# Last attention of an eight-core audio tower: compact decays, eighth power on the query matrices, convolution from PSUM

## The edit

The decays of all 8 heads go into one compact 128x128 block (head by position within a sequence of 16): GpSimd spreads the log decays, one matmul sums them, one exponential follows. A 0/1 mask per sequence and a broadcast multiply then spread them over `mt` and `pt`, so two VectorE operations stand where one stood. The levels drop from four to three; the factor (I + N^8) is multiplied into `pt` instead (`a3_p8`, `a3_pp`). The q k^T products are placed one before and one after the first level. The convolution reads the transposed input straight from PSUM, with the skip connection folded into its tap of weight. The v product is split around other work and read from PSUM without a copy, and the sigmoid comes from ScalarE instead of a reciprocal.

```diff
-            if c != 5:
+            if c not in (5, 6):
...
+        las, ec, em, dec = (big(5376 + 128 * x, 128).rearrange("p (h t) -> p h t", t=T) for x in range(4))
...
-        LEVELS = 4
...
+        SQUARINGS = 3
...
+        def same4():
+            return W("same8").unsqueeze(1).unsqueeze(3).to_broadcast([128, 4, BC, T])
+        def dec4(x):
+            return dec.rearrange("p (g x) t -> p x g t", x=2)[:, x].unsqueeze(2).to_broadcast([128, 4, BC, T])
+        def before8():
+            return W("before16").unsqueeze(1).to_broadcast([128, H, T])
...
+            mm(bank(4), sv, W("a3_v1"), True, False)
             pe.wait_ge(*done("a3_vTcopy"))
             for f in range(4):
-                last = mm(bank(4, 0, 128, rows=64), W("a3_h2", f * 64, (f + 1) * 64), vT3[:, f, :], f == 0, f == 3)
+                last = mm(bank(0, 0, 128, rows=64), W("a3_h2", f * 64, (f + 1) * 64), vT3[:, f, :], f == 0, f == 3)
             o.tell(last, "a3_h")
...
-            o.tell(mm(bank(7, 256, 264), W("incl01"), la3[:, 0, :]), "a3_cum")
+            pe.wait_ge(*done("a3_las"))
+            o.tell(mm(bank(7, 256, 384), W("after01"), las), "a3_after")
             pe.wait_ge(*done("a3_kk"))
...
-            for x in range(2):
-                for b in range(4):
-                    mm(bank(x, b * 128, (b + 1) * 128), la3[:, 0, 2 * b + x:2 * b + x + 1].to_broadcast([128, 128]), W("strict01"),
-                       True, False)
-                    last = mm(bank(x, b * 128, (b + 1) * 128), ident16[:, :], mask16[:, :], False, True)
-                o.tell(last, "a3_cex")
...
             for x in range(2):
                 by_heads(x, 5 + x, kT, "a3_g")
             pe.wait_ge(*done("a3_hsilu"))
-            mm(bank(4), sv, W("a3_v1"), True, False)
             o.tell(mm(bank(4), sh3, W("a3_h1"), False, True), "a3_v")
+            pe.wait_ge(*done("a3_qn"))
+            pe.wait_ge(*done("a3_e"))
...
+                last = nc.tensor.transpose(bank(7, g * 128, (g + 1) * 128), tile(qw, g), W("ident"))
+            o.tell(last, "a3_turnq")
...
-            def level(x, lv):
-                pe.wait_ge(*done(f"a3_n{x}", NREADY[lv]))
+            def square(x, lv):
+                pe.wait_ge(*done(f"a3_n{x}", 1 + 2 * lv))
                 pe.wait_ge(*done(f"a3_u{x}", lv + 1))
                 m = mt[x] if lv == 0 else mw[x]
                 for b in range(4):
-                    c0 = 0 if lv < 2 else 128
-                    last = mm(nu_ps(x, b)[:, c0:192], tile(m, b), nu3[x][:, b, c0:192])
-                if lv < LEVELS - 1:
+                    last = mm(nu_ps(x, b), tile(m, b), nu3[x][:, b, 0:192])
+                if lv < SQUARINGS - 1:
                     for b in range(4):
                         last = mm(bank(5 + x, b * 128, (b + 1) * 128), nu3[x][:, b, 0:128], tile(m, b))
                 o.tell(last, f"a3_lv{x}")
+            turn(0)
+            pe.wait_ge(*done("a3_qT"))
+            by_heads(1, 7, qT, "a3_gq1")
+            turn(1)
             for x in range(2):
-                turn(x)
-            pe.wait_ge(*done("a3_bias"))
-            pe.wait_ge(*done("a3_qn"))
...
-                last = nc.tensor.transpose(bank(7, g * 128, (g + 1) * 128), tile(qw, g), W("ident"))
-            o.tell(last, "a3_turnq")
-            for lv in range(LEVELS):
+                square(x, 0)
+            pe.wait_ge(*done("a3_u0", 1))
+            pe.wait_ge(*done("a3_u1", 1))
+            by_heads(0, 4, qT, "a3_gq0")
+            for lv in range(1, SQUARINGS):
                 for x in range(2):
-                    level(x, lv)
-                if lv == 0:
-                    pe.wait_ge(*done("a3_vh"))
-                    pe.wait_ge(*done("a3_qT"))
-                    for x in range(2):
-                        by_heads(x, (4, 7)[x], qT, "a3_gq")
-            pe.wait_ge(*done("a3_p", 2))
+                    square(x, lv)
             for x in range(2):
-                pe.wait_ge(*done(f"a3_u{x}", LEVELS + 1))
+                pe.wait_ge(*done(f"a3_n{x}", 2 * SQUARINGS))
+                pe.wait_ge(*done(f"a3_p{x}"))
+                for b in range(4):
+                    last = mm(bank(5 + x, b * 128, (b + 1) * 128), nu3[x][:, b, 0:128], tile(pt[x], b))
+                o.tell(last, f"a3_p8{x}")
+            for x in range(2):
+                pe.wait_ge(*done(f"a3_u{x}", SQUARINGS + 1))
+                pe.wait_ge(*done(f"a3_pp{x}"))
...
-            o.tell(A.activation(sh3, bank(4, 0, 128, rows=64), ACT.Exp, scale=-1.0), "a3_hexp")
...
-            o.tell(A.activation(la3[:, 1, :], la3[:, 1, :], ACT.Ln, scale=0.2), "a3_l2e")
+            o.step(A.activation(sh3, bank(0, 0, 128, rows=64), ACT.Exp, scale=-1.0))
+            o.tell_step(A.activation(sh3, sh3, ACT.Ln, bias=one[0:64, 0:1]), "a3_hlog")
...
+            act.wait_ge(*done("a3_after"))
+            o.tell(A.activation(ec, bank(7, 256, 384).rearrange("p (h t) -> p h t", t=T), ACT.Exp), "a3_e")
+            o.tell(A.activation(sh3, sh3, ACT.Exp, scale=-1.0), "a3_hsig")
             act.wait_ge(*done("a3_n2"))
-            o.tell(A.activation(st3[:, 26:34], st3[:, 26:34], ACT.Ln), "a3_lnn")
-            act.wait_ge(*done("a3_bias"))
-            for x in range(2):
-                act.wait_ge(*done("a3_cex", x + 1))
-                for b in range(4):
-                    last = A.activation(tile(dec[x], b), bank(x, b * 128, (b + 1) * 128), ACT.Exp,
-                                        bias=la3[:, 4, 2 * b + x:2 * b + x + 1])
-                o.tell(last, "a3_dec")
-            act.wait_ge(*done("a3_lnk"))
-            o.tell(A.activation(la3[:, 5, :], st3[:, 34:42], ACT.Exp, scale=0.5), "a3_norm")
-            act.wait_ge(*done("a3_v"))
-            o.tell(A.activation(vh3, bank(4), ACT.Copy), "a3_vh")
+            o.step(A.activation(st3[:, 26:34], st3[:, 18:26], ACT.Ln, scale=2.0 ** 20))
+            o.tell(A.activation(la3[:, 5, :], st3[:, 26:34], ACT.Exp, scale=0.5, bias=root[:, 0:1]), "a3_norm")
+            act.wait_ge(*done("a3_turnq"))
+            o.tell(A.activation(qT, h4(bank(7)), ACT.Copy), "a3_qT")
             for x in range(2):
...
                 o.tell(A.activation(nu3[x][:, :, 0:128], h4(bank(5 + x)), ACT.Copy), f"a3_n{x}")
-            act.wait_ge(*done("a3_turnq"))
-            o.tell(A.activation(qT, h4(bank(7)), ACT.Copy), "a3_qT")
-            for lv in range(LEVELS - 1):
+            for lv in range(SQUARINGS):
                 for x in range(2):
                     act.wait_ge(*done(f"a3_lv{x}", lv + 1))
-                    o.tell(A.activation(mw[x], bank(5 + x), ACT.Copy), f"a3_n{x}")
-                    if lv < 2:
-                        act.wait_ge(*done(f"a3_u{x}", lv + 2))
-                        o.tell(A.activation(kb(nu3[x][:, :, 0:128]), nu_all(x, 0, 128), ACT.Copy), f"a3_n{x}")
+                    if lv < SQUARINGS - 1:
+                        o.tell(A.activation(mw[x], bank(5 + x), ACT.Copy), f"a3_n{x}")
+                    act.wait_ge(*done(f"a3_u{x}", lv + 2))
+                    o.tell(A.activation(kb(nu3[x][:, :, 0:128]), nu_all(x, 0, 128), ACT.Copy), f"a3_n{x}")
...
         def a3_dve(dve, o):
-            x, y = bt(xT[:, :]), bt(x3)
+            x, y = bt(bank(7, 0, 128)), bt(x3)
...
-            dve.wait_ge(*done("ln_xT", 5))
-            o.step(V.tensor_scalar(y, x, W("a3_cw", 3, 4), W("a3_cb"), ALU.mult, ALU.add))
+            o.step(V.tensor_scalar(st3[:, 63:64], W("a3_cw", 3, 4), 1.0, None, ALU.add))
+            dve.wait_ge(*done("ln_turned", 6))
+            o.step(V.tensor_scalar(y, x, st3[:, 63:64], W("a3_cb"), ALU.mult, ALU.add))
             for d in (1, 2, 3):
-                o.step(V.scalar_tensor_tensor(out=y[:, :, d:], in0=x[:, :, 0:T - d], scalar=W("a3_cw", 3 - d, 4 - d),
-                                              in1=y[:, :, d:], op0=ALU.mult, op1=ALU.add))
-            o.tell_step(V.tensor_tensor(x3, x3, xT[:, :], ALU.add), "a3_x")
+                tell = o.step if d < 3 else lambda ins: o.tell_step(ins, "a3_x")
+                tell(V.scalar_tensor_tensor(out=y[:, :, d:], in0=x[:, :, 0:T - d], scalar=W("a3_cw", 3 - d, 4 - d),
+                                            in1=y[:, :, d:], op0=ALU.mult, op1=ALU.add))
...
-            dve.wait_ge(*done("a3_hexp"))
-            o.step(V.tensor_scalar(sh3, sh3, 1.0, None, ALU.add))
-            o.step(V.reciprocal(sh3, sh3))
-            o.tell_step(V.tensor_tensor(sh3, sh3, bank(4, 0, 128, rows=64), ALU.mult), "a3_hsilu")
+            o.tell(V.tensor_scalar(qw, bank(2), *st(0), ALU.subtract, ALU.mult), "a3_qraw")
+            n2, rec, fac = st3[:, 18:26], st3[:, 34:42], st3[:, 42:50]
             dve.wait_ge(*done("a3_sq"))
-            o.step(V.tensor_reduce(st3[:, 18:26], h8(sqk), AX_X, ALU.add))
...
-            o.step(V.tensor_scalar(st3[:, 34:42], st3[:, 18:26], 2.0 ** -40, 2.0 ** 60 - 1.0, ALU.is_lt, ALU.mult))
-            o.tell_step(V.scalar_tensor_tensor(out=st3[:, 26:34], in0=st3[:, 34:42], scalar=1.0, in1=st3[:, 18:26], op0=ALU.add,
```

(148 more changed lines are left out.)

## The program it belongs to

```
x  = layernorm(h);  x = x + causal_conv4(x);  q = LN(x Wq);  k = LN(silu(x K2) K1)
v  = silu(x V2) V1;  v = v + silu(v H2) H1        # s,a: silu(x E2) E1, silu(x A2) A1
eta = softplus(s) factor, log decay = -softplus(a)
(I + N) U = V                  N = strictly causal (k k^T) * decay * eta / |k|^2
Y = P U;  h = h + Y Wout + b   P = strictly causal (q k^T) * decay * eta / |k|^2
(I + N)^-1 = (I + N^8)(I + N^4)(I + N^2)(I - N)        since N^16 = 0
```

## Baseline

| | before |
|---|---|
| time, median of 3 | 373.9 us |
| profiled execution: its own time | 375.61 us |
| profiled execution: span of the slowest core (core 3) | 373.8 us |
| spans of the 8 cores | 367.8 to 373.8 us |
| TensorE, VectorE, ScalarE, GpSimd busy, share of the span | 82%, 59%, 39%, 5% |
| last attention on core 3: xT copied to h ready | 294.75 to 332.79 us |
| granted TensorE clock on core 3, 301 to 304, 304 to 308, 308 to 330.6 us | 0.74, 0.77, 1.00 |
| the lowest 1 us slices in it: 303 to 304, 304 to 305 us | 0.50, 0.50 |
| mean granted clock of 301 to 308 us on the other seven cores | 1.00 on six, 0.94 on core 4 |
| chain that ended last, 294.75 to 334 us | TensorE lines over 86% |
| DMA share in 295 to 333 us | 0.00 to 0.02 |

### Profiler output for the unedited kernel

How to read it: one execution, slowest core, us unless ns; L and a number is a source line. 1 busy time by engine, 2 the same in 40 slices (tenths; PEclk the granted TensorE clock), 3 DMA queues, 4 the chain that set the end, 5 groups by cost and what they waited for, 6 DMA issues and landing times.

```text
span 373.8 us, 5772 instructions; the slowest of 8 cores (367.8 to 373.8 us)
## 1 busy us (share of the span) xinstructions
PE 307.4 (82%) x2183; PEld 215.5 (58%) x2183; DVE 222.2 (59%) x476; ACT 146.9 (39%) x412; POOL 17.6 (5%) x32
## 2 busy tenths in 40 slices
PE   0443856887796899999988789999999899989987
PEld 0000012232232226669977777588988778979987
DVE  0355879878878881525776744873887583235122
ACT  2000002420521341326645235935686346337553
POOL 2000000000000000003000200240000002000000
PEclk9999599896999599899999899999999989999999
DMA  7999999999999999952993186000057400003890
GB/s 184 323 342 341 345 344 339 335 327 330 342 344 344 347 319 327 322 186 64 281 346 133 30 231 204 2 0 2 0 174 226 167 0 2 0 2 99 291 270 25
DMA packets 16301, 77.45 MB, mean 207 GB/s; under 512 B 1809, under 2 KB 2321, under 8 KB 15378
## 3 DMA queue, kind: packets, MB, share of 16 engines
q1 hardware_dynamic: 16274, 77.09, 63.0%
HBM read 77.02 MB, written 0.07 MB: 206 GB/s over the span
## 4 chain that ended last, share of the span: by engine, by line
PE 50%; DMA 26%; DVE 14%; ACT 6%; issue 2%; POOL 0%; SPq 0%; DVEq 0%; ACTq 0%
PE banks L179 48%; DMA big<-tok_w 20%; DMA wslot<-ffn 6%; DVE big L257 5%; ACT big L1299 2%; DVE big L1327 1%; DVE stat L298 1%; ACT weights L488 1%; DVE eg L1099 1%; ACT big L1307 1%; POOL big L1273 0%; PE banks L328 0%; SPq L223 0%; DVE xT L311 0%; DVE hN L826 0%
## 5 line engine op out<-in xcount | busy, mean ns | idle before, releaser
L257 DVE TENSOR_TENSOR big<-big,weights 128x1536 f32<-128x1536 f32 (+1 forms) x54 | 90.9, 1698 | 38.0 <-DMA big<-tok_w 37.1
L179 PE MATMUL banks<-big,side 128*32 128x512 f32 (+1 forms) x330 | 68.2, 705 | 46.3 <-DVE big L257 46.3
L179 PE MATMUL banks<-weights 128*128 128x128 f32 (+3 forms) x590 | 80.1, 358 | 0.7 <-ACT weights L488 0.7
L179 PEld LDWEIGHTS banks<-weights 128*128 128x128 f32 (+2 forms) x590 | 56.9, 171 | 30.8 <-issue 25.6
L179 PEld LDWEIGHTS banks<-big,side 128*32 128x32 f32 x330 | 10.2, 117 | 81.8 <-DVE big L257 65.5
L179 PE MATMUL banks<-wslot,hid 128*128 128x128 f32 x324 | 43.3, 278 | 0.9 <-DVE zN L765 0.5
L179 PE MATMUL banks<-xT,wslot 128*128 128x128 f32 x280 | 38.9, 285 | 5.3 <-DMA wslot<-ffn 2.0
L179 PEld LDWEIGHTS banks<-wslot,hid 128*128 128x128 f32 x324 | 39.8, 194 | 1.4 <-DVE hid L751 0.6
L179 PEld LDWEIGHTS banks<-xT,wslot 128*128 128x128 f32 x280 | 35.0, 198 | 7.0 <-DVE hid L751 3.6
L179 PE MATMUL banks<-big 128*128 128x128 f32 (+5 forms) x182 | 28.1, 317 | 0.8 <-DVE big L1022 0.4
L765 DVE SCALAR_TENSOR_TENSOR hN<-banks,gate,hN 128x128 f32<-128x128 f32 x27 | 9.5, 351 | 29.0 <-PE banks L179 29.0
(11 more groups left out here) (365 smaller groups left out, 330.5 us busy)
## 6 DMA issues: line engine op xcount, KB each, us to landing
big<-tok_w SPq DMA_DIRECT2D x51, 768.0 KB, 15.4
wslot<-ffn SPq DMA_DIRECT2D x36, 512.0 KB, 5.6
weights<-pack SPq DMA_DIRECT2D x3, 1193.5 KB, 22.0
wslot<-ffn SPq DMA_DIRECT2D x9, 384.0 KB, 7.8
weights<-pack SPq DMA_DIRECT2D x1, 2934.5 KB, 15.6
weights<-tok_m SPq DMA_DIRECT2D x1, 1728.0 KB, 15.8
weights<-pack SPq DMA_DIRECT2D x1, 1194.0 KB, 10.3
weights<-pack SPq DMA_DIRECT2D x1, 1116.0 KB, 12.1
```

Source lines behind the costliest of these rows:

```text
L179: return nc.tensor.matmul(o, l, r, start=start, stop=stop, skip_group_check=True, **kw)
L257: o.tell(V.tensor_tensor(w, w, m.unsqueeze(2).to_broadcast([128, n, ET, D]), ALU.mult), "tok_masked")
```

## Forecast, written ahead of the run

The last attention's own chain bounds the time, mostly TensorE, which waits for VectorE and ScalarE in the first third. Gains of 0.6 + 1.5 + 0.9 - 0.3 + 0.8 = 3.5 us turn 373.9 into 370.4 us, range 368.2 to 372.6.

## Timing with the edit

New time over old: 0.9939, so faster.

The changed kernel takes 372.81 us (median of 10 runs, 371.50 to 374.86) where the kernel before, run beside it, takes 374.50 us. The ratio is 0.9939, with a 95% interval of 0.9913 to 0.9964: 0.6% faster, or 2.3 us of 374.5 (1.3 to 3.3), where the two medians are 1.7 us apart. The ratios leave out executions in a slower state of the chip, of 400 us and more, which strikes either kernel now and then; the medians in us of two experiments, the per-head decays and the six warm-up pairs, include one each.

What follows compares the result with a forecast made beforehand.

Steps and rivals of the forecast that it cites:

- within 1%: Whole kernel: the outcome class of a time within 1% of the kernel before, chance 0.48.
- Opening: Start of the attention: the copy to xT and the skip addition, 0.29 us each, leave the path; 0.6 us less.
- Up to the first level: Ahead of level 0: one exponential replaces eight, despite masks, weightings and an earlier q k^T product; starts about 1.5 us earlier.
- Levels: Half levels: one q k^T product moved ahead, 0.9 us less; masking and weighting the other delays half 1, 0.3 us back.
- Eighth power: End of attention: one 192-column level, N^8 product, copy, addition and Y take 6.2 instead of 7.0 us, 0.8 less.
- The slower side: Before level 0: thinner TensorE work halves the clock through three half levels, about 378.5 us; over 1% slower, chance 0.06.

Runs made afterwards that it cites:

- the six warm-up pairs: The changed kernel with 6 warm-up matmul pairs instead of 10 ahead of the attention: 372.40 us, ratio 0.9933 to the kernel before.

## Looking back

### Why the prediction came true in its direction, and where its sum failed

**The outcome and its main cause.** The kernel became 0.6% faster (ratio 0.9939, 0.9913 to 0.9964). Of the 2.3 us, 1.24 us are shown in the changed stage: 37.10 us before and 35.86 us after, from the transposition of the input to the addition that ends the attention. All of it comes ahead of the update of half 0 that closes the first level, which stands at 18.56 us instead of 19.81. Two parts of the change carry it. With the per-head decays put back alone the stage took 37.37 us, 1.51 us more; up to 0.8 us of that is a VectorE operation that met a GpSimd multiply there. With the v product put back whole alone it took 36.72 us, 0.86 us more: the transposes of q behind that product then start at 14.00 us instead of 13.17. The two add up to more than 1.24, and no run shows why. One reason can be read from the rows: the change also puts a q k^T product ahead of the first level, and the transposes of half 1 behind it start 0.4 us after their input is ready (15.60 against 15.17 us), so up to about 0.4 us went there, by an estimate. The transposes of q, which I said now stand ahead of that level, stood there before too.

**Forecast.** I said 370.4 us for 373.9, a gain of 3.5 us. The measured ratio makes 371.6 us of 373.9: inside the range of 368.2 to 372.6, and in the class "within 1%", which I had given 0.48. But the stage gained a third of the sum, and the rest of the measured gain was not among my terms. With the stage's 1.24 us alone the time would have been 372.7 us, just outside the range: that it fell inside is in part luck.

**Opening, 0.6 us forecast, 0.21 us measured.** The convolution did become shorter: it ended 1.96 us after the transposition, against 2.65 in the profile of before. What failed was that the saving would reach the path. Twenty warm-up matmuls, 2.4 us, stood in TensorE's list ahead of the first product, which started at 2.49 us instead of 2.70. With 12 instead of 20 it started at 2.01 us and the stage took 35.38 us. The whole 0.69 us was there and the filler hid most of it.

**Up to the first level, 1.5 us forecast, 1.04 us measured** (1.25 less the 0.21 above). The decays do carry a gain, as I said, but the sum behind it was not right. I counted the exponentials of 2.18 us that went; the split of the v product, which I named nowhere, turned out to be worth 0.86 us by itself, so the other parts together gave less than the 1.5 us.

**Levels, 0.9 less 0.3 us forecast, nothing measured.** From the update after the first level to the end of the second, 8.41 us became 8.40. Both terms were mis-sized. I took half of the 1.8 us of the two q k^T products as the gain from moving one of them. But TensorE was busy 1.7 us with both side by side before and 1.2 us with the one left, so about 0.5 us went. VectorE's order gave that back: the mask and weighting of the other product, 0.69 us each, stood in front of the update of half 1, which started 23.28 us after the transposition though its matmuls had ended at about 20.7. With only this order turned round the stage took 35.32 us, 0.54 us less. I had put the cost at 0.3 us.

The masking is two passes over 512 columns with nothing gained by the operand's place: 0.69 us from PSUM and 0.69 us from SBUF. The Trainium skill, page "VectorE: DVE Perf Modes", section "The perf-mode tier table (the rule you actually need)", gives the two-input `tensor_tensor` in fp32 the same 1x rate in either place; the trace agrees.

**Eighth power, 0.8 us forecast, 0.03 us measured.** This is the step that failed outright. I wrote 6.2 us for a level of 192 columns, the N^8 product, its copy and addition, and Y. It took 7.1 us (7.07 in one stretch), against 6.97 before; with four levels in the changed kernel it took 7.03 and the whole stage 35.89 us against 35.86. TensorE had less to do (48 matmul records against 63), but its busy time in that stretch fell only to 6.71 us, from 6.93 before and 6.99 with four levels, and its idle time rose to 0.36 us from 0.04. The saved level was replaced by a series of update, copy, product and addition: 4.29 us from the last update to the copy of Y, against 1.66 us with four levels. I put the saved work too high and took no idle time for the new handovers.

**The slower side.** I feared that thinner work would let TensorE's clock fall. It was 1.00 in the stage on all eight cores of the changed kernel. In the kernel before it fell on two of sixteen traced cores, to 1.2 GHz for some slices, for 1.09 us of the stage (38.19 against 37.10). I then took the idle wait for the copy of vT as its cause. With the v product put back whole, and with it that wait, the clock stayed at 1.00 on all eight cores of one execution. So the wait alone is not enough, and the cause of the fall stays open. The Trainium skill, page "TensorE: Matmul & The Clock Gate", section "What's actually happening", says that the number of matmuls at the low clock at the start varies from run to run of the same kernel. The two traces of the kernel before, with two cores and with none, show such a variation in the middle of a kernel.

**What stays open.** The stage accounts for 1.24 us, and the mean span of a core fell by about 2.0 us (370.4 to 368.4), the ratio by 1.3 to 3.3 us. The remaining 0.8 us or so was not located (0.5 us if the medians, 1.7 us apart, are taken). The falls of the clock are a candidate: the two cores' 1.09 us would average to 0.14 us over the sixteen. The executions averaged for the two kernels are not the same set of comparisons, and a core's span varies by several microseconds, mostly outside the stage, so a part of it may be chance. In all five variants of the changed kernel, too, the mean span lay lower against the kernel before than the stage accounts for, by 0.1 to 0.8 us.

### What to carry to other kernels

When a change shortens one engine's work, ask what that engine's list holds right behind and ahead of it: a filler matmul, or a long VectorE job in front of a short one that others wait for, cost 0.48 and 0.54 us here, in a stage whose whole gain was 1.24 us. Trading a level of matmuls for a product that needs a copy and an addition pays only where something else fills the handovers; here 15 fewer matmul records, 0.28 us of busy time, were worth 0.03 us. And for changes of a microsecond in a kernel of 370, compare a stage between two events on all cores: it repeated within 0.04 us, where the ratio of whole runs was uncertain by a quarter of a per cent.

### What the runs showed of the hardware

A VectorE operation of 8 columns on SBUF took 0.94 us instead of 0.17 while GpSimd ran a 128x512 multiply of 1.10 us, and it ended 0.03 us after that multiply; it did so on all eight cores, with the per-head decays put back. The neighbour of the same width right ahead of it took 0.17 us, but it started 0.02 us before that multiply. The Trainium skill, page "SBUF — State Buffer", section "Terms", calls the port pair that VectorE and GpSimd share exclusive, held for the full instruction, with the loser blocked; the rows fit this, and in the kernel before, with GpSimd idle, the operation took 0.17 us; no run changed the multiply alone.

The timeline shows idle time of TensorE's weight load and of its matmuls separately: 0.75 us of the one stood beside none of the other, while a 512-column product was running.

Two q k^T products on different halves of the rows kept TensorE busy for 1.7 us together, one alone for 1.2 us.

GpSimd's multiply of 128x512 took 1.09 us, VectorE's 0.69 us, a factor of 1.6.
